# Results accumulated into memory by DMA, h tiles ahead of a numerator, and rests begun between leading products

## The chip, the core and the metric

The kernel runs on one core of a Trainium2 chip. The metric is device time in microseconds for one execution; the time of a kernel is the median of its runs. The profile shows one execution, engine by engine: TensorE (PE, with its weight loads PEld), VectorE (DVE), ScalarE (ACT), GpSimd (POOL) and the DMA queues, whose issuing engines here are SyncE (SP), ScalarE and, in the changed kernel, GpSimd.

## The reference

For each of four batches of 256 tokens with 256 channels, a two-way recurrence, and then a gated feed-forward layer with ternary weights, added to x:

```
decay = exp(-exp(w)) * (0.5 + 0.5*tf);  tf = sigmoid(sum(time_emb))          # per batch and channel
ek = exp(min(k, 30));  ekv = ek * v                                          # k and v are the same input
forward and backward scans over the tokens: a = a*decay + ekv;  b = b*decay + ek
euk = exp(min(u + k, 30))
num = nf + nb - ekv + euk*v;  den = df + db - ek + euk
y = sigmoid(x) * num / max(den, 1e-8) * (0.8 + 0.2*tf)
g = (y @ gate_w.T) * gate_s;  up = (y @ up_w.T) * up_s                       # 256 -> 704
out = x + ((silu(g) * up) @ down_w.T) * down_s                               # 704 -> 256
```

## The kernel before

Channels lie on the partitions: two halves (HC) of 128, with the 256 tokens of a batch along the free dimension. The four batches go through one pipeline, each engine's work written out by hand in program order; semaphores are the only link between engines, so an instruction that waits holds up everything behind it on its engine.

Per batch, VectorE scans forward (`forward`, L395) and backward (`backward`, L404), forms the denominator and the numerator (`sums`, L419 and L422), multiplies the numerator by the gate (`gated`, L429 for batches 0 and 1; GpSimd's L213 for 2 and 3), and then splits the quotient into a leading part and a rest, y_hi and y_lo (`quotient_parts`, L439 to L447). The reciprocal in between is ScalarE's: a logarithm (L289) and an exponential (L293), ahead of which a table is loaded (L354), and behind which the table of the silus is loaded again (L362). TensorE multiplies y_hi and y_lo by the gate and up weights into six PSUM banks, gu0 to gu5 (`gate_up`, L582: 22 matmuls for each part). ScalarE takes a silu of each bank (L302), VectorE multiplies it by up into an h tile (`hidden`, L457), and TensorE multiplies the h tiles by the down weights into the bank dn (`down_whole`, L599). For batch 2 the last two tiles and for batch 3 all tiles are split into h_hi and h_lo first (copies on GpSimd, L240, and ScalarE, L308; differences on VectorE, L466 and L472), and their products run at L614.

`result` on VectorE (L480) scales dn, adds x, and SP stores the sum (L185; the last batch in two halves, L187 on SP and L370 on ScalarE).

The batches overlap: while TensorE does the gate/up and down products of batch b, VectorE scans batch b+1 and b+2. In the loop over b = 1 to 3 (from L526) VectorE does the backward scan of b, its sums, the h tiles of b-1, the forward scan of b+1, and the quotient of b. GpSimd multiplies the exponentials of batches 2 and 3 by k (L202), caps and multiplies the bonus term (L217, L219). A one-element flag (L485) tells TensorE by a branch (L671, L672) which of two copies of the weights to use; the copy with the suffix hi is made by DMA on SP's queue (L176, L182).

The names that the prediction uses: the flag is flag_i; the numerator is in the tile bonus; wd's copy is wd_hi; the h tiles are hdn.

Of the kernel before, what the change touches and what calls it, by code (L numbers as in the profile page):

```python
# [9 lines left out]
P = 128  # L10
B, T, H, COND = 4, 256, 256, 64
INTER = 704
HC = H // P
# [27 lines left out]
def build(nc, x_in, k_in, chan_in, wgu_in, wd_in, out):  # L41
# [5 lines left out]
    with ExitStack() as ctx:  # L47
# [58 lines left out]
        res = sb("res", [P, 2, HC, T])  # L106
# [12 lines left out]
        out_s = [sem("out_stored0"), sem("out_stored1")]  # L119
# [18 lines left out]
        dn_s, res_s = sem("down_ready"), sem("res_ready")  # L138

# [23 lines left out]
        def _(sp):  # L163
# [22 lines left out]
            sp.wait_ge(res_s, HC * (B - 1) + 1)  # L186
            sp.dma_start(out[:, B - 1, 0], res[:, (B - 1) % 2, 0]).then_inc(out_last_s, 16)  # L187
            sp.wait_ge(out_s[0], 16 * (B // 2))
            sp.wait_ge(out_s[1], 16 * (B // 2 - 1))
# [3 lines left out]
        def _(pool):  # L193
# [48 lines left out]

        @block.scalar
        def _(act):
# [64 lines left out]

            def weight_lows(weights, landed, n):  # L310
# [58 lines left out]
            act.wait_ge(res_s, HC * B)  # L369
            act.dma_start(out[:, B - 1, 1], res[:, (B - 1) % 2, 1]).then_inc(out_last_s, 16)  # L370

        @block.vector
        def _(dve):
# [40 lines left out]
            def sums(b):  # L414
# [305 lines left out]
```

## Time and profile before

| | us |
|---|---|
| median of 3 runs (lowest, highest) | 69.97 (69.87, 70.26) |
| profiled execution, device time | 69.49 |
| its span | 67.7 |
| VectorE busy | 57.1 |
| ScalarE busy | 48.5 |
| TensorE busy | 45.6 |
| GpSimd busy | 17.8 |

The span runs from the first to the last event of the profile; device time includes what lies around it. Busy times overlap, so they don't add up to the span. The chain of waits is followed back from the last instruction: at each step to what released it, or to the instruction before it on its engine. Lines such as L457 are lines of the kernel.

### The profile page before, as it was taken

The numbers are of one execution on the slowest core, as the hardware profiler recorded it, in microseconds if no ns is written. First come the engines' busy times: TensorE is split into PE (matmuls) and PEld (weight loads), VectorE is DVE, ScalarE is ACT, GpSimd is POOL, SyncE is SP. The second block draws the span as 40 slices with busy tenths as digits, with TensorE's granted clock in tenths as the row PEclk, the third lists the DMA queues.
The fourth block names the chain that finished last, engine by engine and source line by source line (L and its number), as shares of the span: only waits on it lengthen the run. The fifth ranks groups of instructions, "written<-read, shape, count | busy, mean of one in ns | idle before, by whom it ended". The sixth has DMA issues, their size and how long they took to land.

```text
span 67.7 us, 894 instructions
## 1 busy us (share of the span) xinstructions
PE 45.6 (67%) x284; PEld 39.9 (59%) x284; DVE 57.1 (84%) x90; ACT 48.5 (72%) x84; POOL 17.8 (26%) x26
## 2 busy tenths in 40 slices
PE   0030000009999793999999599999999699998500
PEld 0020000006689692887899488789998499987300
DVE  0028999999999999999999999999999795899900
ACT  3448579999999999999937999800899952934000
POOL 3002000015000005998000799900005200590000
PEclk9999999999999999999999999999999999999985
DMA  0789999999994000000000040000400000000062
GB/s 0 178 186 219 421 406 428 417 353 399 284 409 178 0 10 0 0 0 0 0 5 5 0 165 0 0 0 0 155 0 0 0 0 10 0 0 0 10 229 81
DMA packets 2886, 7.70 MB, mean 114 GB/s; under 512 B 448, under 2 KB 704, under 8 KB 2880
## 3 DMA queue, kind: packets, MB, share of 16 engines
q1 hardware_dynamic: 2592, 7.47, 31.2%
q10 hardware_dynamic: 288, 0.14, 0.7%
q8 instruction: 4, 0.07, 0.4%
q14 instruction: 2, 0.02, 0.1%
HBM read 4.34 MB, written 1.05 MB: 80 GB/s over the span
## 4 chain that ended last, share of the span: by engine, by line
DVE 40%; PE 21%; ACT 18%; issue 7%; DMA 5%; POOL 2%; DVEq 1%
PE gu L582 13%; DVE fwd L395 9%; PE dn L599 8%; DVE ek L404 7%; DVE hdn L457 6%; DMA chan<-chan_in 5%; ACT wjunk L313 4%; DVE res L480 3%; ACT lnd L289 2%; DVE h_lo L466 2%; DVE y_hi L439 2%; DVE den L419 2%; ACT L333 2%; POOL h_hi L240 2%; DVE bonus L422 2%
## 5 line engine op out<-in xcount | busy, mean ns | idle before, releaser
L599 PE MATMUL dn<-hdn,wd 128*128 128x256 f32 (+1 forms) x64 | 14.9, 386 | 2.0 <-DVE hdn L457 2.0
L302 ACT ACTIVATE sg<-gu,gu_scale 128x256 f32<-128x256 f32 (+1 forms) x24 | 10.4, 473 | 7.4 <-PE gu L582 7.4
L599 PEld LDWEIGHTS dn<-hdn,wd 128*128 128x128 f32 (+1 forms) x64 | 11.7, 189 | 4.4 <-DVE hdn L457 1.3
L582 PE MATMUL gu<-y_hi,wgu_hi 128*128 128x256 f32 x84 | 12.0, 301 | 0.5 <-DVE y_hi L439 0.5
L582 PEld LDWEIGHTS gu<-y_hi,wgu_hi 128*128 128x128 f32 x84 | 11.2, 204 | 1.8 <-DVE y_hi L439 0.9
L457 DVE SCALAR_TENSOR_TENSOR hdn<-gu,gu_scale,sg 128x256 f32<-128x256 f32 (+1 forms) x24 | 10.5, 476 | 1.1 <-ACT sg L302 0.9
L565 PE MATMUL gu<-y_hi,wgu 128*128 128x256 f32 x8 | 4.1, 671 | 10.3 <-DVE y_hi L439 10.3
L582 PE MATMUL gu<-y_lo,wgu_hi 128*128 128x256 f32 x88 | 11.0, 280 | 0.0
L582 PEld LDWEIGHTS gu<-y_lo,wgu_hi 128*128 128x128 f32 x88 | 10.6, 188 | 0.0
L395 DVE TENSOR_TENSOR_SCAN fwd<-dk,ek 128x1028 f32<-128x1028 f32 (+1 forms) x5 | 9.4, 1871 | 0.2
L404 DVE TENSOR_TENSOR_SCAN ek<-dk,fwd 128x1028 f32<-128x1028 f32 (+1 forms) x5 | 9.3, 1862 | 0.0
L565 PEld LDWEIGHTS gu<-y_hi,wgu 128*128 128x128 f32 x8 | 2.3, 324 | 10.8 <-issue 10.4
L213 POOL TENSOR_TENSOR bonus<-bonus,th 128x512 f32<-128x512 f32 x2 | 2.6, 1282 | 13.1 <-DVE bonus L422 13.1
L202 POOL TENSOR_TENSOR ek<-ek,k 128x512 f32<-128x512 f32 x2 | 2.4, 1184 | 10.0 <-ACT sg L302 10.0
L219 POOL TENSOR_TENSOR bonus<-euk,k 128x512 f32<-128x512 f32 x2 | 4.6, 2278 | 0.2
L489 DVE TENSOR_SCALAR kc<-k 128x256 f32<-128x256 f32 x2 | 0.5, 288 | 4.1 <-DMA k<-k_in 4.1
L240 POOL TENSOR_SCALAR h_hi<-hdn 128x256 fp32r<-128x256 f32 x4 | 2.4, 608 | 5.6 <-DVE hdn L457 5.4
L362 ACT ACT_TABLE_LOAD x3 | 3.8, 1283 | 0.1
L354 ACT ACT_TABLE_LOAD x3 | 3.8, 1283 | 0.1
L217 POOL TENSOR_SCALAR euk<-euk 128x512 f32<-128x512 f32 x2 | 3.8, 1916 | 0.2
L260 ACT ACTIVATE euk<-k,chan 128x256 f32<-128x256 f32 x8 | 3.6, 492 | 0.0
L658 PE MATMUL dn<-chan,ones 64*128 64x4 f32 x2 | 0.6, 348 | 4.4 <-DMA chan<-chan_in 4.4
(66 smaller groups left out, 72.3 us busy)
## 6 DMA issues: line engine op xcount, KB each, us to landing
wgu<-wgu_in SPq DMA_DIRECT2D x2, 704.0 KB, 7.9
wgu_hi<-wgu SPq DMA_DIRECT2D x2, 704.0 KB, 4.8
k<-k_in SPq DMA_DIRECT2D x4, 256.0 KB, 5.4
x<-x_in SPq DMA_DIRECT2D x4, 256.0 KB, 6.0
wd<-wd_in SPq DMA_DIRECT2D x1, 768.0 KB, 6.2
wd_hi<-wd SPq DMA_DIRECT2D x1, 768.0 KB, 4.1
out<-res SPq DMA_DIRECT2D x3, 256.0 KB, 2.3
out<-res SPq DMA_DIRECT2D x1, 128.0 KB, 2.7
```

Of the source, the lines that this page charges most:

```text
L217: nc.gpsimd.tensor_scalar(euk[:, b], euk[:, b], EXP_CAP, EXP_CAP, ALU.min, ALU.min).then_inc(cap_s, 1)
L219: nc.gpsimd.tensor_tensor(bonus[:, b % 2], euk[:, b], k[:, b], ALU.mult).then_inc(bonus_s, 1)
L240: nc.gpsimd.tensor_scalar(h_hi[:, SPLIT.index(B - 1), j], hdn[:, (B - 1) % 2, j], 1.0, 1.0, ALU.mult, ALU.mult).then_inc(hhi_p, 1)
L302: nc.scalar.activation(sg[0:rows, j], gu[j][0:rows, 0], ACT.Silu, scale=gu_scale[0:rows, b, j:j + 1]).then_inc(sg_s, 1)
L354: act.preload_act_table_set("natural_log_exp_and_others")
L362: act.preload_act_table_set("silu_and_others")
L395: nc.vector.tensor_tensor_scan(flat(fwd, b % 2, c0, c1), dk[:, b, c0 * ROW:c1 * ROW], flat(ek, b, c0, c1), 0.0, ALU.mult, ALU.add).then_in ...
L404: nc.vector.tensor_tensor_scan(flat(ek, b, c0, c1)[:, ::-1], dk[:, b, 1 + c0 * ROW:1 + c1 * ROW][:, ::-1], flat(fwd, b % 2, c0, c1)[:, ::- ...
L457: nc.vector.scalar_tensor_tensor(hdn[0:rows, b % 2, j], up, gu_scale[r0:P, b, NJ + j:NJ + j + 1], sg[0:rows, j], ALU.mult, ALU.mult).then_ ...
L565: nc.tensor.matmul(gu[0][:, s], wgu[:, c, s], y_hi[:, 0, c].bitcast(F32), start=s == 0 and c == 0, stop=False)
L582: last = nc.tensor.matmul(gu[j][:, s], w_gu[:, c, 2 * j + s], as_read(part[:, b % 2, c]), start=first and s == 0 and c == 0, stop=final an ...
L599: last = nc.tensor.matmul(dn[:, c], wd[0:rows, j, c * P:(c + 1) * P], hdn[0:rows, b % 2, j], start=j == 0 and c == 0, stop=j == NF and c = ...
```

## The change

Three parts:

- **Results.** The results of batches 0 to 2 leave VectorE. SP copies x of these batches straight into the output (memory to memory), ahead of wd's copy in its queue. ScalarE scales dn into an SBUF tile (`scale_down`), and GpSimd issues a DMA that adds this tile to the output (`result` on GpSimd, with `accum_op`). Only the last batch's result stays on VectorE. TensorE's `down_whole` now waits for ScalarE's copies where it waited for VectorE's results.
- **Order on VectorE, ScalarE and GpSimd at batch 1.** VectorE does the flag, the denominator, the six h tiles of batch 0, the numerator, the forward scan of batch 2 and then the gate; ScalarE does batch 1's tanh behind the first silus; GpSimd waits for batch 1's numerator only ahead of its bonus product.
- **Order of the last gate/up.** `gate_up_last` starts the rests of batch 3 after the leading products of four of the six tiles.

The core of the diff:

```diff
+            sp.dma_start(out[:, 0:B - 1], x_in[:, 0:B - 1]).then_inc(x_out_s, 16)
             sp.wait_ge(wd_s, 16)
             sp.dma_start(wd_hi[:, :, :].bitcast(F32), wd[:, :, :]).then_inc(wd_hi_s, 16)
+            sp.wait_ge(res_s, 1)
+            sp.dma_start(out[:, B - 1, 0], res[:, 0]).then_inc(out_last_s, 16)
             for b in range(B - 1):
-                sp.wait_ge(res_s, HC * (b + 1))
-                sp.dma_start(out[:, b], res[:, b % 2]).then_inc(out_s[b % 2], 16)
+                sp.wait_ge(sum_s[b], 16)
...
+            def result(b):
+                pool.wait_ge(x_out_s, 16)
+                pool.wait_ge(dscaled_s, HC * (b + 1))
+                pool.dma_start(out[:, b], down_scaled[:, b], accum_op=ALU.add).then_inc(sum_s[b], 16)
+
             def bonuses(b):
...
+                pool.wait_ge(num_s, b)
                 pool.wait_ge(cap_s, b - 1)
...
-                if b == 2:
-                    pool.wait_ge(gated_s, b)
-                else:
-                    gated(b - 1)
+                if b == 3:
+                    gated(2)
                 weigh_values(b)
                 bonuses(b)
+                result(b - 2)
             gated(B - 1)
...
+            result(B - 2)
...
+            def scale_down(b):
+                act.wait_ge(dn_s, b + 1)
+                for c in range(HC):
+                    nc.scalar.activation(down_scaled[:, b, c], dn[:, c], ACT.Copy, scale=col(C_DS + c)).then_inc(dscaled_s, 1)
...
-            tanhs(1)
             for b in range(1, B):
                 for j in range(NJ):
                     silu(b - 1, j)
+                if b == 1:
+                    tanhs(1)
...
+                if b < B - 1:
+                    scale_down(b - 1)
                 act.preload_act_table_set("silu_and_others")
...
             for j in range(NJ):
                 silu(B - 1, j)
+            scale_down(B - 2)
             for j in range(ON_POOL, NJ):
                 h_lead(B - 1, j)
...
+                if b == 1:
+                    weigh(1)
+                    den_sum(1)
+                    for j in range(NJ):
+                        hidden(0, j)
+                    num_sum(1)
+                    forward(2)
+                    gated(1)
...
-            result(B - 2)
-            result(B - 1)
+            result()
...
+            def gate_up_last(w_gu, as_read):
+                pe.wait_ge(yhi_s, B)
+                for j in range(4):
+                    gate_up_tile(y_hi, B - 1, j, w_gu, as_read)
+                pe.wait_ge(ylo_s, B)
+                gate_up_tile(y_lo, B - 1, 0, w_gu, as_read)
+                gate_up_tile(y_hi, B - 1, 4, w_gu, as_read)
+                gate_up_tile(y_lo, B - 1, 1, w_gu, as_read)
+                gate_up_tile(y_hi, B - 1, NF, w_gu, as_read)
+                for j in range(2, NJ):
+                    gate_up_tile(y_lo, B - 1, j, w_gu, as_read)
```

`gate_up_tile` is the body of the old loop over tiles, with its waits; `den_sum` and `num_sum` are the two halves of `sums`. For batches 2 and 3 VectorE's order is as before, without the results.

VectorE's program from batch 1's backward scan (ek written from fwd) to batch 2's, before:

```order
L404 SCALAR_TENSOR_TENSOR ek<-dk,fwd 128x1028
L419 SCALAR_TENSOR_TENSOR den<-euk,ek 128x512
L422 TENSOR_TENSOR bonus<-bonus,ek 128x512
L429 SCALAR_TENSOR_TENSOR bonus<-th,bonus 128x512
L485 TENSOR_SCALAR flag_i<-dn 1x1
L457 SCALAR_TENSOR_TENSOR hdn<-gu,gu_scale,sg 128x256 x5
L457 SCALAR_TENSOR_TENSOR hdn<-gu,gu_scale,sg 64x256
L395 SCALAR_TENSOR_TENSOR fwd<-dk,ek 128x1028
L439 SCALAR_TENSOR_TENSOR y_hi<-rec,bonus 128x512
```

The flag stands behind the sums and the gate, the six h tiles behind the flag. The same stretch now:

```order
L421 SCALAR_TENSOR_TENSOR ek<-dk,fwd 128x1028
L503 TENSOR_SCALAR flag_i<-dn 1x1
L436 SCALAR_TENSOR_TENSOR den<-euk,ek 128x512
L477 SCALAR_TENSOR_TENSOR hdn<-gu,gu_scale,sg 128x256 x5
L477 SCALAR_TENSOR_TENSOR hdn<-gu,gu_scale,sg 64x256
L442 TENSOR_TENSOR bonus<-bonus,ek 128x512
L412 SCALAR_TENSOR_TENSOR fwd<-dk,ek 128x1028
L449 SCALAR_TENSOR_TENSOR bonus<-th,bonus 128x512
L459 SCALAR_TENSOR_TENSOR y_hi<-rec,bonus 128x512
```

The flag and the h tiles have moved ahead of the numerator and the gate; the instructions are the same.

TensorE's program from the down products of batch 2's first four tiles (into dn) through the last gate/up (into gu), before:

```order
L599 MATMUL dn<-hdn,wd 128x256 x8
L582 MATMUL gu<-y_hi,wgu_hi 128x256 x22
L582 MATMUL gu<-y_lo,wgu_hi 128x256 x22
L614 MATMUL dn<-h_hi,wd_hi 128x256 x2
L614 MATMUL dn<-h_lo,wd_hi 128x256 x2
L614 MATMUL dn<-h_hi,wd_hi 128x256 x2
```

All leading products stand ahead of all rests. The same stretch now:

```order
L640 MATMUL dn<-hdn,wd 128x256 x8
L603 MATMUL gu<-y_hi,wgu_hi 128x256 x16
L603 MATMUL gu<-y_lo,wgu_hi 128x256 x4
L603 MATMUL gu<-y_hi,wgu_hi 128x256 x4
L603 MATMUL gu<-y_lo,wgu_hi 128x256 x4
L603 MATMUL gu<-y_hi,wgu_hi 128x256 x2
L603 MATMUL gu<-y_lo,wgu_hi 128x256 x14
L655 MATMUL dn<-h_hi,wd_hi 128x256 x2
```

The rest of tile 0 follows 16 leading products instead of 22, and that of tile 1 stands two tiles' leading products further on; the count of matmuls is unchanged.

## Rows read from the trace of the kernel before

**Rows 1.** The page: its head, and busy time, share and instructions of each engine.

```profile
span 67.7 us, 894 instructions
PE 45.6 (67%) x284; PEld 39.9 (59%) x284; DVE 57.1 (84%) x90; ACT 48.5 (72%) x84; POOL 17.8 (26%) x26
```

**Rows 2.** The chain that ended last, in order of time: start us, us, what.

```profile
26.94 0.21 issue
...
27.39 0.16 issue
...
37.47 0.79 DVE res L480 x2
```

**Rows 3.** Timeline of VectorE: start us, us, engine, line, operation, out<-in, count.

```profile
25.98 2.55 DVE L457 SCALAR_TENSOR_TENSOR hdn<-gu,gu_scale,sg 128x256 f32<-128x256 f32 x6
...
36.78 0.69 DVE L422 TENSOR_TENSOR bonus<-bonus,ek 128x512 f32<-128x512 f32 x1
...
38.17 2.56 DVE L457 SCALAR_TENSOR_TENSOR hdn<-gu,gu_scale,sg 128x256 f32<-128x256 f32 x6
...
43.09 0.69 DVE L439 SCALAR_TENSOR_TENSOR y_hi<-rec,bonus 128x512 fp32r<-128x512 f32 x1
...
55.29 0.69 DVE L447 SCALAR_TENSOR_TENSOR y_lo<-rec,rest 128x512 fp32r<-128x512 f32 x1
...
62.74 0.88 DVE L480 SCALAR_TENSOR_TENSOR res<-dn,chan,x 128x256 f32<-128x256 f32 x2
63.53 0.87 DVE L480 SCALAR_TENSOR_TENSOR res<-gu,chan,x 128x256 f32<-128x256 f32 x2
```

**Rows 4.** Timeline of ScalarE; in brackets the idle time before and its releaser.

```profile
35.91 2.70 ACT L302 ACTIVATE sg<-gu,gu_scale 128x256 f32<-128x256 f32 x6 [1.38 <-PE gu L582]
...
47.70 2.71 ACT L302 ACTIVATE sg<-gu,gu_scale 128x256 f32<-128x256 f32 x6 [3.97 <-PE gu L582]
50.44 1.28 ACT L354 ACT_TABLE_LOAD   x1
...
61.04 0.94 ACT L308 ACTIVATE h_hi<-hdn 128x256 fp32r<-128x256 f32 x2 [1.14 <-DVE hdn L457]
```

**Rows 5.** Timeline of TensorE's matmuls.

```profile
27.00 5.63 PE L599 MATMUL dn<-hdn,wd 128*128 128x256 f32 x24 [1.14 <-DVE hdn L457]
...
38.79 5.61 PE L599 MATMUL dn<-hdn,wd 128*128 128x256 f32 x24 [0.82 <-DVE hdn L457]
...
53.86 2.84 PE L582 MATMUL gu<-y_hi,wgu_hi 128*128 128x256 f32 x22 [0.53 <-DVE y_hi L439]
56.54 2.73 PE L582 MATMUL gu<-y_lo,wgu_hi 128*128 128x256 f32 x22
...
59.57 0.39 PE L614 MATMUL dn<-h_hi,wd_hi 128*128 128x256 f32 x2
...
63.29 0.28 PE L614 MATMUL gu<-h_hi,wd_hi 128*128 128x256 f32 x1
```

**Rows 6.** TensorE's second reading of the flag: ns min/median/max, first and last start us.

```profile
L671 PEldq TENSOR_LOAD <-flag_i x1: 313/313/313, 26.2 to 26.2; - x1
```

**Rows 7.** Timeline of GpSimd.

```profile
29.41 2.53 POOL L219 TENSOR_TENSOR bonus<-euk,k 128x512 f32<-128x512 f32 x1
37.60 1.28 POOL L213 TENSOR_TENSOR bonus<-bonus,th 128x512 f32<-128x512 f32 x1 [5.67 <-DVE bonus L422]
38.83 1.19 POOL L202 TENSOR_TENSOR ek<-ek,k 128x512 f32<-128x512 f32 x1
```

**Rows 8.** A stretch: its us, busy time of each engine, granted clock, DMA share, GB/s.

```profile
20.00:22.00 2.00, 2.00 (x14) 2.00 (x14) 2.00 (x6) 2.00 (x3) 0.00 (x0) 1.00 0.52 212
```

**Rows 9.** DMA issues: out<-in, engine, operation, count, KB each, median us to landing.

```profile
wgu<-wgu_in SPq DMA_DIRECT2D x2, 704.0 KB, 7.9
...
wd_hi<-wd SPq DMA_DIRECT2D x1, 768.0 KB, 4.1
out<-res SPq DMA_DIRECT2D x3, 256.0 KB, 2.3
```

More of the change, by code:

```diff
@@ L118, in build @@
         out_last_s = sem("out_stored_last")
-        out_s = [sem("out_stored0"), sem("out_stored1")]
+        x_out_s, sum_s = sem("x_in_output"), [sem(f"out_accumulated{b}") for b in range(B - 1)]
         zeros_s, ones_s, guard_s = sem("zeros_ready"), sem("ones_ready"), sem("guard_ready")
@@ L366, in _ @@
                 silu(B - 1, j)
+            scale_down(B - 2)
             for j in range(ON_POOL, NJ):
                 h_lead(B - 1, j)
-            act.wait_ge(res_s, HC * B)
-            act.dma_start(out[:, B - 1, 1], res[:, (B - 1) % 2, 1]).then_inc(out_last_s, 16)
+            act.wait_ge(res_s, HC)
+            act.dma_start(out[:, B - 1, 1], res[:, 1]).then_inc(out_last_s, 16)
         @block.vector
@@ L512, in _ @@
             backward(0, 1)
-            sums(0)
+            den_sum(0)
+            num_sum(0)
             gated(0)
@@ L527, in _ @@
                 backward(b)
-                ahead = 3 if b == B - 1 else 0
-                for j in range(ahead):
-                    hidden(b - 1, j)
-                sums(b)
                 if b == 1:
-                    gated(1)
-                    weigh(1)
-                if b == 2:
-                    result(0)
-                for j in range(ahead, NJ):
-                    hidden(b - 1, j)
-                if b + 1 < B:
-                    forward(b + 1)
+                    weigh(1)
[4 more added lines that the diff above has]
+                    forward(2)
+                    gated(1)
+                elif b == 2:
+                    den_sum(2)
+                    num_sum(2)
+                    for j in range(NJ):
+                        hidden(1, j)
+                    forward(3)
+                else:
+                    for j in range(3):
+                        hidden(2, j)
+                    den_sum(3)
+                    num_sum(3)
+                    for j in range(3, NJ):
+                        hidden(2, j)
                 quotient_parts(b)
-                if b == 2:
-                    result(1)
             hidden_rest(B - 2, 0)
@@ L568, in first_bank, with gate_up_tile @@
                         total_lows(0)
-            def gate_up(b, w_gu, as_read):
-                for part, ready in ((y_hi, yhi_s), (y_lo, ylo_s)):
-                    pe.wait_ge(ready, b + 1)
-                    first, final = part is y_hi, part is y_lo
-                    for j in range(1 if b == 0 and first else 0, NJ):
-                        if b >= 1 and first:
-                            pe.wait_ge(hdn_s, NJ * (b - 1) + j + 1)
-                        n = 2 if j < NF else 1
-                        for s in range(n):
-                            for c in range(HC):
-                                last = nc.tensor.matmul(gu[j][:, s], w_gu[:, c, 2 * j + s],
-                                                        as_read(part[:, b % 2, c]),
-                                                        start=first and s == 0 and c == 0,
-                                                        stop=final and s == n - 1 and c == HC - 1)
-                        if final:
-                            last.then_inc(gu_s, 1)
-                    if b == 0 and first:
-                        total_lows(1)
+            def gate_up_tile(part, b, j, w_gu, as_read):
+                first, final = part is y_hi, part is y_lo
+                if b >= 1 and first:
+                    pe.wait_ge(hdn_s, NJ * (b - 1) + j + 1)
+                n = 2 if j < NF else 1
+                for s in range(n):
+                    for c in range(HC):
+                        last = nc.tensor.matmul(gu[j][:, s], w_gu[:, c, 2 * j + s], as_read(part[:, b % 2, c]),
+                                                start=first and s == 0 and c == 0,
+                                                stop=final and s == n - 1 and c == HC - 1)
+                if final:
+                    last.then_inc(gu_s, 1)
@@ new lines, in gate_up @@
+            def gate_up(b, w_gu, as_read):
+                pe.wait_ge(yhi_s, b + 1)
+                for j in range(1 if b == 0 else 0, NJ):
+                    gate_up_tile(y_hi, b, j, w_gu, as_read)
+                if b == 0:
+                    total_lows(1)
+                pe.wait_ge(ylo_s, b + 1)
+                for j in range(NJ):
+                    gate_up_tile(y_lo, b, j, w_gu, as_read)
+            def gate_up_last(w_gu, as_read):
[9 more added lines that the diff above has]
+                    gate_up_tile(y_lo, B - 1, j, w_gu, as_read)
```

24 lines of the change are left out of this document (11 added, 13 removed).

## The prediction

> **What bounds the kernel now.** I read the page first: in a span of 67.7 us VectorE is busy 84%, ScalarE 72%, TensorE 67% [rows 1]. No single engine is full, so the question is which one the end waits for in each stage. The chain of waits answers it [rows 2]. From the first scan of batch 1 until 38.7 us the chain stays on VectorE without a hole but for two stalls (0.21 and 0.16 us, among the h tiles of batch 0). At 38.79 it goes over to TensorE (the 24 down matmuls of batch 1 [rows 5], then gate/up of batch 2), from there through ScalarE's silus, a table load, a logarithm and an exponential to the last batch's y_hi, which releases TensorE's last gate/up at 53.86 [rows 5], and then over TensorE, ScalarE, VectorE and GpSimd in turn to the end. So time taken from VectorE is worth its full price ahead of 38.7 us, little between there and 53 us, and in the tail only what the last results wait for. The timelines of the engines then give durations and slack for each step [rows 3 to 7], the stretch table and the DMA issues the room on the queues [rows 8, 9].
>
> Times below are on the profiled execution: 69.49 us of device time, 1.79 of it outside the span. It lies 0.48 below the median of the runs (69.97), so the forecast is the median plus the change.
>
> **1. The stretch of batch 0's h tiles.** VectorE has the same work as before between the end of batch 1's backward scan and batch 1's y_hi, in another order: flag, den, six h tiles, numerator, scan, gate, where it was den, numerator, gate, flag, six h tiles, scan. What can go are the two stalls on the silus, 0.37 us together [rows 2]. ScalarE's tanh of batch 1 moves behind the silus, so these start about half a microsecond earlier, but the h tiles also start earlier, at about 24.7 instead of 25.98 (numerator and gate, 0.69 each less their overlap, no longer stand ahead [rows 3]), and catch up with silus that TensorE feeds as it goes. I take half: 0.20, with 0 and 0.37 as ends. Nothing new is late: the reciprocal that y_hi needs still comes behind the same two tanhs and six silus on ScalarE, and the forward scan of batch 2 needs GpSimd's product, which starts at the first silu, so earlier too.
>
> The flag is now written about 2 us earlier. TensorE read it at 26.2 and began at 27.00 after 1.14 us of idling [rows 5, 6]; it can now begin at about 26. That is needed in part only: TensorE had its gate/up of batch 1 done 0.82 us before batch 1's first h tile, at 37.97 [rows 5], and with that tile 0.99 earlier (step 2) it must be done by 37.8. So 0.2 of the early start is used, and the rest is room.
>
> **2. Batch 0's result leaves VectorE.** Two instructions, 0.79 us on the chain at 37.47 [rows 2]. They stand straight ahead of batch 1's first h tile, and everything later hangs on that one: -0.79. With step 1, the h tile starts at 38.17 - 0.99 = 37.18 [rows 3]. TensorE is free by then (step 1), and the shift of 0.99 runs down the chain to the last gate/up, 53.86 to 52.87. Four things could stand in its way:
> - Batch 2's y_hi at 43.09 [rows 3] needs the scan of batch 3, which needs GpSimd's gate and product (1.28 + 1.19 us [rows 7]) behind batch 2's numerator. Before, the result stood between numerator and h tiles, and GpSimd had that much room. Now the numerator ends 0.2 earlier, the product at about 39.8, and VectorE wants it at 37.18 + 2.59 = 39.8: a wait of 0 to 0.1, and TensorE does not need that y_hi before about 43.4.
> - ScalarE's two scaled copies of batch 0 stand ahead of the table load for the silus. Nearest row: two copies of 128x256 in 0.94 us [rows 4]. ScalarE idled 1.38 us ahead of those silus [rows 4], and VectorE does not ask for the first of them before 37.2. Cost 0; without that cover 0.94.
> - The copies of batch 1 wait for its down matmuls, which end at 38.79 + 5.61 = 44.40 before [rows 5]. 0.94 and the load's 1.28 [rows 4] give 46.6, against the silus at 47.70 [rows 4]; all three shift together. Room 1.1 us.
> - The result of batch 1 leaves VectorE too (0.79 more), but there VectorE is no longer on the chain: worth nothing.
>
> **3. The order of the last gate/up.** TensorE runs 44 matmuls from 53.86, 22 of them in 2.68 us (the rests start at 56.54), 0.122 each [rows 5]. y_lo is ready at 55.29 + 0.69 = 55.98 [rows 3]. Before, 22 leading products covered this with 0.56 us to spare. Now 16 stand ahead of the first rest: 53.86 + 1.95 = 55.81, which is before y_lo, so TensorE stalls 0.2. Counted in matmuls, tile 0 is complete after 20 instead of 26 (0.73 earlier, less the stall: 0.5), tile 1 after 28 instead of 30 (even), tiles 2 and 3 after 34 and 38 as before, so 0.2 later. VectorE's remainder of the first three tiles waits for GpSimd's third copy and stands behind the fourth h tile; both hang on tiles 2 and 3. So this part costs 0.2. Ends: -0.5, if an early tile 0 were what the tail waits for, and +0.4, if the stall also breaks TensorE's run; I take +0.2, since tiles 2 and 3 decide.
>
> **4. Batch 2's result leaves the end.** VectorE did it from 62.74 and could start the last two results only at 63.53, ending at 64.40 [rows 3]. TensorE's last matmul starts at 63.29 and takes 0.28 [rows 5], so without that work the second of the two could have started at 63.6 and ended at 64.05: -0.35, ends 0 and -0.79. ScalarE takes the work over, as two copies between the last silu and its own two h copies. The down sum of batch 2 ends at 59.57 + 0.39 before [rows 5], now 59.96 - 0.99 + 0.2 = 59.2; plus 0.94, ScalarE is free at 60.1. Its h copy was at 61.04 [rows 4], now wanted at about 60.25. It fits with 0.1 to spare.
>
> **5. The DMAs.** SP's queue gets a copy of three batches of x, 0.77 MB, from memory to memory, ahead of the copy of wd. wd's copy is the last transfer in the queue, and between 20 and 22 us the engines are busy for 0.52 only [rows 8], so I put its landing at 22 at the latest. At a full queue's 400 GB/s or so (212 GB/s at a share of 0.52 [rows 8]) the new transfer adds 1.9 us, so 23.9; if reading and writing the same memory makes it as long as wd's copy took from issue to landing, 4.1 [rows 9], 26.1. TensorE asks for wd's copy at about 25.9 (27.00 less 1.14 idle [rows 5]); with 0.8 us from there to its first matmul, as from 26.2 to 27.00, it would begin at 26.9 in the worse case, 0.1 later than step 1 needs. Cost 0, ends 0 and 0.1. The three stores of results on SP (2.3 us to landing each [rows 9]) go.
>
> GpSimd issues three accumulating transfers of 256 KB. The trace has no such thing. For the issue I bound by GpSimd's own instructions, 1.19 to 2.53 us [rows 7]; for the landing by the plain store's 2.3 from below and the 7.9 of a load on a full queue from above [rows 9]. I take 1.2 and twice 2.3, since an accumulation reads before it writes: 5.8 us. The first two have room: batch 0's is issued at about 34.2, and the next thing behind it on GpSimd, the gate of batch 2, waits for a numerator at 37.3; batch 1's comes at 44 with nothing behind it until 49. The last starts when ScalarE has scaled batch 2, at 60.1 or so, and lands at 65.9. The span now ends 3.3 us after the last result (67.7 less 64.40); shifted, at 66.56. So 5.8 is hidden with 0.6 to spare, and the accumulation decides from 6.4 us on.
>
> A sentence from the Trainium skill bears on that: "DMA: Bandwidth & Descriptors", section "Anatomy of one DMA — SWDGE (gpsimd) path", puts such a transfer at about 2.0 us plus its bytes at 436 GB/s; for 256 KB an estimate of 2.6 us, by which the last accumulation would land at 62.7. No run so far shows it, and the sum would be the same.
>
> **Sum.** -0.20 - 0.79 + 0.20 - 0.35 = -1.14 us: 68.35 on the profiled execution, 68.8 on the median of the runs.
>
> **Rivals.**
> - *The last accumulation ends the kernel.* From 6.4 us between the end of ScalarE's copies and landing it takes over, and from 67.7 - 60.1 = 7.6 the kernel is slower than before. By the upper ends it would be 2.5 + 7.9 = 10.4; midway between 5.8 and 10.4 is 8.1, landing at 68.2, 1.65 behind the 66.56 of the forecast: 70.5. For it: it is the one operation with no row, at the very end, and GpSimd's spans do stretch beside VectorE's (2.53 us for the product at 29.41 [rows 7]). Against it: a plain store of that size takes 2.3. The Trainium skill, "SBUF — State Buffer", section "SBUF: two separate sides", warns that descriptors written by GpSimd wait while VectorE runs an operation in its two-port mode; whether VectorE's work at 60 us is of that kind no row says.
> - *The copy of x holds up TensorE.* If wd's copy lands after 26.0, TensorE's gate/up of batch 1 ends behind the first h tile, and each further microsecond counts in full. At 27, 0.9 beyond my upper end, 1.0 is lost: 69.8, no change. Against it: half of the queue's time from 20 to 22 is free [rows 8].
> - *The issue of an accumulation stops GpSimd.* Batch 0's stands ahead of the gate of batch 2. From 3.1 us (34.2 to 37.3) it delays gate, product, the scan of batch 3 and y_hi; 0.5 more is hidden. At 4.7 us the whole gain is gone: 69.9, no change. Against it: GpSimd's longest instruction here has 2.53.
>
> **How the numbers follow.** Forecast 0.65 (own range 68.2 to 69.5: the ends of steps 1, 3 and 4), last accumulation 0.15, copy of x 0.10, GpSimd stopped 0.10. A difference under 0.5%, 0.35 us, can't be told from none here, so faster means below 69.6. The forecast gives 0.62 of its 0.65 to faster, the copy 0.05, GpSimd 0.03, a mild form of the first rival 0.02: 0.72. Slower is most of the first rival and a little of the others: 0.14. The rest, 0.14, is no change. The range, 68.1 to 70.3, leaves out the heavy half of the first rival and little below.
>
> **What would show it.** In the new profile: the first h tile of batch 1 at about 37.2 on VectorE, the last gate/up at about 52.9, released by y_hi, and y_hi right behind ScalarE's exponential; TensorE waiting about 0.2 for y_lo after 16 leading products; the last result ending near 63.3, and after it only the store. Step 2 is wrong if TensorE, not VectorE, releases that first h tile's matmul; step 3 if GpSimd's third copy comes no later against y_hi than before; step 5 if the last thing waited for is an accumulation, or if TensorE starts batch 0's down matmuls after 27.

## The result and the profile after

The changed kernel takes 70.63 us (median of 4 runs, 70.60 to 70.75) against 69.92 (69.84 to 70.26) for the kernel before, run beside it: 1.0109 times as long, 95% interval 1.0071 to 1.0146. The forecast was 68.8 with a range up to 70.3: the sign was wrong and the time lies outside the range. On the profiled executions it is 70.67 against 69.49, +1.18 where -1.14 was forecast. By the medians the loss is 0.71: the profiled execution of the kernel before lies 0.43 below that median, that of the changed kernel 0.04 above its own. When the changed kernel was run again, one of five executions took 72.75 us, and its ratio there leaves that one out.

The page of the changed kernel, head and busy times, to set against [rows 1]:

```profile
span 68.8 us, 903 instructions
PE 45.4 (66%) x284; PEld 39.4 (57%) x284; DVE 55.8 (81%) x84; ACT 51.0 (74%) x90; POOL 22.7 (33%) x29
```

VectorE lost six instructions and 1.3 us of work, GpSimd gained three instructions and 4.9 us. The three new ones, the issues of the accumulations, take 2.8 us together, so other things on GpSimd became longer: the cap of batch 3 by 2.05 us and the bonus product of batch 2 by 0.66, while that of batch 3 became 0.57 shorter. VectorE's timeline shows where the end was lost first (start us, us, engine, line, operation, out<-in, count; in brackets the idle time before and its releaser):

```profile
24.65 2.57 DVE L477 SCALAR_TENSOR_TENSOR hdn<-gu,gu_scale,sg 128x256 f32<-128x256 f32 x6
27.25 0.69 DVE L442 TENSOR_TENSOR bonus<-bonus,ek 128x512 f32<-128x512 f32 x1
27.86 2.29 DVE L412 TENSOR_TENSOR_SCAN fwd<-dk,ek 128x1028 f32<-128x1028 f32 x1
30.07 1.71 DVE L449 SCALAR_TENSOR_TENSOR bonus<-th,bonus 128x512 f32<-128x512 f32 x1
31.89 0.69 DVE L459 SCALAR_TENSOR_TENSOR y_hi<-rec,bonus 128x512 fp32r<-128x512 f32 x1
32.61 0.69 DVE L462 SCALAR_TENSOR_TENSOR prod<-den,y_hi 128x512 f32<-128x512 f32 x1
...
37.60 0.69 DVE L442 TENSOR_TENSOR bonus<-bonus,ek 128x512 f32<-128x512 f32 x1
38.21 2.56 DVE L477 SCALAR_TENSOR_TENSOR hdn<-gu,gu_scale,sg 128x256 f32<-128x256 f32 x6
...
53.16 0.69 DVE L459 SCALAR_TENSOR_TENSOR y_hi<-rec,bonus 128x512 fp32r<-128x512 f32 x1 [0.81 <-ACT rec L301]
...
60.02 0.96 DVE L486 TENSOR_TENSOR h_lo<-hdn,h_hi 128x768 fp32r<-128x768 f32 x1
...
63.62 0.88 DVE L498 SCALAR_TENSOR_TENSOR res<-gu,chan,x 128x256 f32<-128x256 f32 x2 [0.54 <-PE gu L655]
```

The h tiles of batch 0 do start 1.33 us earlier than in [rows 3]. The gate (L449), a 128x512 instruction like the ones around it, takes 1.71 us where its neighbours take 0.69. So y_hi of batch 1 starts at 31.89. In the kernel before, VectorE's timeline has the gate and this y_hi so:

```profile
25.30 0.69 DVE L429 SCALAR_TENSOR_TENSOR bonus<-th,bonus 128x512 f32<-128x512 f32 x1
...
30.89 0.69 DVE L439 SCALAR_TENSOR_TENSOR y_hi<-rec,bonus 128x512 fp32r<-128x512 f32 x1
```

y_hi is 1.00 later, then. The stretch from there on is shorter than before (no result ahead of the h tiles), and the first h tile of batch 1 starts at 38.21 against 38.17 [rows 3]: everything that step 2 saved was spent on the gate.

GpSimd's timeline says what stood beside the gate, and when the last accumulation was issued:

```profile
28.04 3.19 POOL L227 TENSOR_TENSOR bonus<-euk,k 128x512 f32<-128x512 f32 x1
34.75 1.06 POOL L219 DMA_DIRECT2D out<-down_scaled  x1 [3.52 <-ACT down_scaled L321]
...
40.94 3.97 POOL L223 TENSOR_SCALAR euk<-euk 128x512 f32<-128x512 f32 x1
...
61.78 0.89 POOL L219 DMA_DIRECT2D out<-down_scaled  x1 [0.53 <-ACT down_scaled L321]
```

The product (L227) begins inside the scan at 27.86 and ends at 31.23, 1.1 us after the scan. The gate ends 0.55 us later, at 31.78, as if it had begun to run only there.

TensorE's timeline, to set against [rows 5]:

```profile
26.89 5.63 PE L640 MATMUL dn<-hdn,wd 128*128 128x256 f32 x24 [0.99 <-DVE hdn L477]
...
38.83 5.61 PE L640 MATMUL dn<-hdn,wd 128*128 128x256 f32 x24 [0.75 <-DVE hdn L477]
...
53.90 2.13 PE L603 MATMUL gu<-y_hi,wgu_hi 128*128 128x256 f32 x16 [0.62 <-DVE y_hi L459]
56.08 0.74 PE L603 MATMUL gu<-y_lo,wgu_hi 128*128 128x256 f32 x4
```

Up to the last gate/up the chain is where it was: 53.90 against 53.86.

The rest is lost after the last result. Two stretches of the end, first the changed kernel's (columns as in [rows 8], the last two DMA share and GB/s):

```profile
63.00:64.00 1.00, 0.94 (x6) 0.58 (x5) 0.46 (x2) 0.00 (x0) 0.00 (x0) 1.00 0.89 82
64.00:65.00 1.00, 0.00 (x0) 0.00 (x0) 0.49 (x2) 0.00 (x0) 0.00 (x0) 1.00 1.04 133
65.00:66.00 1.00, 0.00 (x0) 0.00 (x0) 0.00 (x0) 0.00 (x0) 0.00 (x0) 1.00 0.82 225
```

and the same microseconds of the kernel before:

```profile
63.00:64.00 1.00, 0.57 (x4) 0.36 (x4) 1.00 (x4) 0.00 (x0) 0.00 (x0) 1.00 0.00 0
64.00:65.00 1.00, 0.00 (x0) 0.00 (x0) 0.40 (x2) 0.00 (x0) 0.00 (x0) 1.00 0.57 213
65.00:66.00 1.00, 0.00 (x0) 0.00 (x0) 0.00 (x0) 0.00 (x0) 0.00 (x0) 0.75 0.56 190
```

The DMA engines are full at 64 to 65 us while they move 133 GB/s; before, a share of 0.57 moved 213. The DMA issues of the changed kernel (KB each, median us from issue to landing; compare [rows 9]) name the transfers:

```profile
out<-x_in SPq DMA_DIRECT2D x1, 768.0 KB, 9.2
wd_hi<-wd SPq DMA_DIRECT2D x1, 768.0 KB, 8.0
out<-down_scaled POOLq DMA_DIRECT2D x3, 256.0 KB, 4.8
out<-res SPq DMA_DIRECT2D x1, 128.0 KB, 2.3
out<-res ACTq DMA_DIRECT2D x1, 128.0 KB, 3.8
```

The last half result goes out on ScalarE's queue, issued at 64.53 (64.43 before), and lands 3.8 us later; before it took 2.8:

```profile
out<-res ACTq DMA_DIRECT2D x1, 128.0 KB, 2.8
```

Those are +0.1 and +1.0, and the span grew by 1.1. In the traces of two experiments below that have no accumulation (the last gate/up alone and the order at batch 1 alone, both in the kernel before) this store took 3.1 and 3.3. So of the 1.0 some 0.3 to 0.5 can belong to this one execution of the kernel before, about as much as lies between +1.18 here and 0.71 by the medians. What SP waits for at the end gives the order of the landings:

```profile
SPq L190 <- DMA out<-down_scaled: 2.1, 1, 2.1
SPq L191 <- DMA out<-res: 1.7, 1, 1.7
```

SP waits for the accumulation first, and 1.7 us more for the store. The accumulation landed at 66.6 and did not end the kernel; the store behind it did.

### The profile page after: what moved, and what is told of

Read it like the earlier page. It is cut to its first block, busy times and chain, and to the rows that moved or that the text cites. A ratio compares the mean times of both kernels' runs of the same rounds, so it can differ in the third digit from the quotient of the medians.

```text
span 68.8 us, 903 instructions
## 1 busy us (share of the span) xinstructions
PE 45.4 (66%) x284; PEld 39.4 (57%) x284; DVE 55.8 (81%) x84; ACT 51.0 (74%) x90; POOL 22.7 (33%) x29
## 4 chain that ended last, share of the span: by engine, by line
DVE 41%; PE 20%; ACT 19%; issue 6%; DMA 5%; DVEq 1%; POOL 1%; ACTq 0%
PE gu L603 11%; DVE fwd L412 9%; PE dn L640 8%; DVE ek L421 7%; DVE hdn L477 6%; DMA chan<-chan_in 5%; ACT wjunk L326 4%; DVE h_lo L486 2%; DVE bonus L449 2%; ACT lnd L297 2%; DVE prod L462 2%; DVE y_hi L459 2%; DVE rest L465 2%; DVE bonus L442 2%; ACT L346 2%
## 5 line engine op out<-in xcount | busy, mean ns | idle before, releaser
L603 PEld LDWEIGHTS gu<-y_hi,wgu_hi 128*128 128x128 f32 x84 | 10.7, 194 | 2.0 <-DVE y_hi L459 1.5
L603 PE MATMUL gu<-y_lo,wgu_hi 128*128 128x256 f32 x88 | 11.5, 282 | 0.0
L223 POOL TENSOR_SCALAR euk<-euk 128x512 f32<-128x512 f32 x2 | 5.9, 2954 | 0.2
L227 POOL TENSOR_TENSOR bonus<-euk,k 128x512 f32<-128x512 f32 x2 | 4.7, 2326 | 0.3
L219 POOL DMA_DIRECT2D out<-down_scaled x3 | 2.8, 949 | 4.1 <-ACT down_scaled L321 4.1
L321 ACT ACTIVATE down_scaled<-dn,chan 128x256 f32<-128x256 f32 x6 | 2.5, 468 | 2.0 <-PE dn L640 1.9
```

The costliest lines, as they stand in the source:

```text
L219: pool.dma_start(out[:, b], down_scaled[:, b], accum_op=ALU.add).then_inc(sum_s[b], 16)
L603: last = nc.tensor.matmul(gu[j][:, s], w_gu[:, c, 2 * j + s], as_read(part[:, b % 2, c]), start=first and s == 0 and c == 0, stop=final an ...
```

## The experiments

Theory A, formed from these two traces: (1) GpSimd's product and VectorE's gate both read two tiles in SBUF and can't run at once; the new order puts the gate right behind the scan, where the product, itself held by the scan, is due. (2) The last accumulation lands in time, but its load on the DMA engines delays the last store by about 1 us. (3) The order of the last gate/up costs 0.2 to 0.4. The rivals stand in each expectation.

**Without the collision.** GpSimd's product of batch 2 waits until VectorE has done the gate:

```diff
                 pool.wait_ge(num_s, b)
+                if b == 2:
+                    pool.wait_ge(gated_s, 2)
                 pool.wait_ge(cap_s, b - 1)
```

> Changed kernel, with GpSimd's product of batch 2 (28.04 to 31.23, two inputs from SBUF) waiting for VectorE's gate of batch 1. Theory A: the gate took 1.71 us instead of 0.69 because that product ran and held the gate back. Then the gate takes 0.7 again, batch 1's y_hi starts at 30.8 instead of 31.9, batch 1's first h tile at 37.2 to 37.4 instead of 38.2, and the time falls by 0.6 to 0.9, to 69.7 to 70.0 (TensorE's gate/up of batch 1 ends near 37.9 and caps the gain). Rival B: the gate is slow for a reason of its own at this place (its input was just written by ScalarE): it still takes 1.7, and the time stays at 70.6.

Measured: 70.27, 1.0073 times the kernel before (1.0036 to 1.0111). VectorE's timeline of this kernel:

```profile
30.05 0.67 DVE L451 SCALAR_TENSOR_TENSOR bonus<-th,bonus 128x512 f32<-128x512 f32 x1
30.83 0.69 DVE L461 SCALAR_TENSOR_TENSOR y_hi<-rec,bonus 128x512 fp32r<-128x512 f32 x1
31.55 1.13 DVE L464 SCALAR_TENSOR_TENSOR prod<-den,y_hi 128x512 f32<-128x512 f32 x1
```

GpSimd's:

```profile
30.85 1.28 POOL L229 TENSOR_TENSOR bonus<-euk,k 128x512 f32<-128x512 f32 x1 [2.98 <-DVE bonus L451]
```

The gate is back at 0.67 and the product at 1.28, so both had held each other. Now the product meets y_hi and prod. y_hi, whose other input rec lies in PSUM, keeps its 0.69; prod, with two inputs in SBUF, is held until 32.13, when the product ends, and takes 1.13. Of 1.06 won at y_hi, 0.62 is left at the first h tile of batch 1 (37.59). TensorE takes half of that again: in this run it began batch 0's down products only at 27.66, since wd's copy was issued at 19.24 and landed 7.5 us later, at about 26.7 (26.05 in the changed kernel), and it had none of its idle time left ahead of batch 1's at 38.52. That copy lands before the edit has any effect (the product would have started at 28.0), so its lateness belongs to this execution and not to the edit. So part (1) holds. The gain is smaller than the 0.6 to 0.9 expected: in the trace the hold moved to the next instruction with two such inputs, and the late copy took more.

**Without the last accumulation.** It is left out, so batch 2's output stays x:

```diff
-            for b in range(B - 1):
+            for b in range(B - 2):
                 sp.wait_ge(sum_s[b], 16)
...
-            result(B - 2)
```

> Changed kernel without the accumulating transfer of batch 2 (batch 2's output stays x). Theory A: the last store on ScalarE's queue takes 3.8 us to landing instead of 2.8 because the last accumulation still occupies the DMA engines (share 0.8 to 1.0 from 63 to 66 us). Then the store takes 2.8 again and the time falls by 1.0, to 69.6. Rival B: the store is late for another reason (the two half stores, or memory still writing); it stays at 3.8 and the time at 70.6.

Measured: 69.27, 0.9941 (0.9911 to 0.9971). The last results start at 63.61, as in the changed kernel, but the last store now lands in 2.4 us, less than the 2.8 expected, and the span is 67.4:

```profile
out<-res ACTq DMA_DIRECT2D x1, 128.0 KB, 2.4
```

The 1.4 us lie wholly behind the last result.

**Half of it.** Is it the number of transfers or what they load on the engines? Half of the last accumulation, 128 KB, is issued in the same place; the other half of batch 2's output stays x:

```diff
-            result(B - 2)
+            pool.wait_ge(x_out_s, 16)
+            pool.wait_ge(dscaled_s, HC * (B - 1))
+            pool.dma_start(out[:, B - 2, 0], down_scaled[:, B - 2, 0], accum_op=ALU.add).then_inc(sum_s[B - 2], 16)
```

> Changed kernel with only half of the last accumulating transfer (128 KB; the second half of batch 2's output stays x). Theory A: the last store is late because the accumulation still fills the DMA engines, so the delay goes with its bytes: the store takes about 3.1 to landing (3.8 to 4.1 with 256 KB, 2.4 with none), and the time lies half-way, 0.5 to 0.8 below the changed kernel. Rival B: it is the presence of an accumulation, whatever its size: the store stays at 3.8 or more.

Measured: 69.64, 1.0005 (0.9971 to 1.0039). Its accumulation lands in 3.2 us and its last store in 2.8, a little less than the 3.1 expected, and between 2.4 with none and 3.8 with all:

```profile
out<-res ACTq DMA_DIRECT2D x1, 128.0 KB, 2.8
```

The DMA queues from 61 to 69 us (packets, MB, share of 16 engines), first of the changed kernel, q0 being the accumulation, q1 and q10 the two stores:

```profile
q0 software_dynamic: 144, 0.26, 27.5%
q1 hardware_dynamic: 144, 0.13, 5.1%
q10 hardware_dynamic: 144, 0.13, 4.8%
```

and of this kernel:

```profile
q0 software_dynamic: 144, 0.13, 14.1%
```

The packets are the same 144, the bytes and the engines' time are half. So the delay follows the size of the accumulation, and the rival, its presence whatever its size, falls. What in the size does it is not separated: half the bytes load the engines less and are also done sooner, at about 64.8 instead of 66.6. And the load is not the whole of it: in the changed kernel q10 moves 75 of its 144 packets between 65 and 66 us and 60 between 66 and 67, where without the accumulation it moves 135 between 65 and 66; yet from 66 on no packet of the accumulation runs, and the engines are busy for 0.27 only. Byte for byte, an accumulation costs the DMA engines 2.7 times what a store costs (27.5 over 0.26 against 5.1 over 0.13).

**The old order of the last gate/up**, in the changed kernel:

```diff
-                gate_up_last(w_gu, as_read)
+                gate_up(3, w_gu, as_read)
```

> Changed kernel with the order of the last gate/up as before (all leading products, then all rests). Theory A: the new order costs 0.3 to 0.4, a stall of 0.23 for y_lo and a broken run; VectorE's remainder of the first three tiles then starts 6.5 us after batch 3's y_hi instead of 6.86, and the last result ends 0.35 earlier. The time falls by 0.35, to 70.3, or by less if the last accumulation still runs when the stores go. Rival B: the early first tile is worth something in the tail: no change or up to 0.4 slower.

Measured: 70.53, 1.0115 (1.0072 to 1.0159), which can't be told from the changed kernel. In its profile the difference of the first three tiles starts at 59.64 instead of 60.02 and the last results at 63.23 instead of 63.62, but the store takes 3.9 us. Its span is 68.5. The order costs 0.39 up to the last result. In the profiled execution 0.3 of that reaches the end of the span; the median shows none of it, so what it costs in time stays open here.

**The new order of the last gate/up**, alone in the kernel before:

```diff
-                gate_up(3, w_gu, as_read)
+                last_gate_up(w_gu, as_read)
```

> The order of the last gate/up alone, on the kernel before. Theory A: TensorE stalls 0.2 for y_lo and once more at the restart, tiles 2 and 3 come 0.3 to 0.35 later, the last result with them: 0.2 to 0.4 slower than before. Rival B: an early first tile helps the tail: no change or faster.

Measured: 69.90, 1.002 (0.9991 to 1.0049), which can't be told from no change. In the trace the last results start at 63.82 instead of 63.53, with the first rest at 56.00 after 16 leading products from 53.82. The direction is that of step 3; the size, 0.2 to 0.4, is below what the times can show.

**The copy of x behind wd's copy**, in the changed kernel:

```diff
-            sp.dma_start(out[:, 0:B - 1], x_in[:, 0:B - 1]).then_inc(x_out_s, 16)
             sp.wait_ge(wd_s, 16)
             sp.dma_start(wd_hi[:, :, :].bitcast(F32), wd[:, :, :]).then_inc(wd_hi_s, 16)
+            sp.dma_start(out[:, 0:B - 1], x_in[:, 0:B - 1]).then_inc(x_out_s, 16)
```

> Changed kernel with the copy of x into the output behind wd's copy in SP's queue instead of ahead. wd's copy lands near 22 instead of 26.05, and TensorE begins batch 0's down products at about 26.0 instead of 26.89. Theory A: this start is not what the time hangs on, as TensorE waits for batch 1's y_hi (31.9) before its next gate/up: no change, 70.6 within 0.15. Rival B: the late weights hold TensorE up: the time falls by 0.5 or more.

Measured: 70.8, 1.0168 (1.0109 to 1.0227): no gain. TensorE's timeline shows why:

```profile
25.67 5.54 PE L640 MATMUL dn<-hdn,wd 128*128 128x256 f32 x24
32.55 2.84 PE L603 MATMUL gu<-y_hi,wgu_hi 128*128 128x256 f32 x22 [1.34 <-DVE y_hi L459]
```

wd's copy lands in 4.7 us instead of 8.0 and TensorE begins 1.2 us earlier, only to wait 1.34 us for the y_hi that the gate delays. In the changed kernel the copy costs nothing because something else is later.

**The changed kernel once more**, beside the next three:

> The changed kernel itself, beside the others of this group on one chip: 1.1% slower than before, as at first.

Measured: 70.75 (median of 5 runs, 70.47 to 72.75), 1.0119 (1.0067 to 1.0171). The loss repeats.

**The results alone.** Accumulated results as in the changed kernel, with the old order at batch 1 and the old last gate/up:

```diff
-                    weigh(1)
                     den_sum(1)
-                    for j in range(NJ):
-                        hidden(0, j)
                     num_sum(1)
-                    forward(2)
                     gated(1)
+                    weigh(1)
+                    for j in range(NJ):
+                        hidden(0, j)
+                    forward(2)
...
-                gate_up_last(w_gu, as_read)
+                gate_up(3, w_gu, as_read)
```

> The results part alone: the changed kernel with the orders of batch 1 and of the last gate/up as before. Theory A (three separate costs: the gate held up by GpSimd's product 1.0, the last gate/up 0.35, the last accumulation on the store 1.0 to 1.4): the gate takes 0.69 again and batch 1's first h tile starts near 37.4, but the late copy of wd lets TensorE begin its down products only near 38.4; the last result ends 0.6 to 0.9 earlier than in the changed kernel, the last store still takes 3.8 to 4.1. Against before: 0.2 to 0.6 slower, 0.5 to 0.8 faster than the changed kernel. Rival B (the results part itself costs what was lost, and the orders nothing): as slow as the changed kernel.

Measured: 69.64, 0.9978 (0.9953 to 1.0003), better than the 0.2 to 0.6 slower that was expected, and not to be told from the kernel before. The gate takes 0.69 and the first h tile of batch 1 starts 0.74 earlier than in the kernel before; that gain reaches the last result, where the end adds to it:

```profile
25.34 0.69 DVE L449 SCALAR_TENSOR_TENSOR bonus<-th,bonus 128x512 f32<-128x512 f32 x1
...
37.43 2.56 DVE L477 SCALAR_TENSOR_TENSOR hdn<-gu,gu_scale,sg 128x256 f32<-128x256 f32 x6
...
62.46 0.88 DVE L498 SCALAR_TENSOR_TENSOR res<-gu,chan,x 128x256 f32<-128x256 f32 x2 [0.54 <-PE gu L655]
```

The last results are 1.07 earlier than [rows 3]. The last store then takes 3.9 us instead of 2.8, and the whole 1.07 is given back. Steps 2 and 4 are real; the last accumulation eats them.

**The order at batch 1 alone**, in the kernel before: the h tiles of batch 0 ahead of the numerator, scan and gate, with GpSimd's and ScalarE's part of it and the plain results:

```diff
+                    weigh(1)
+                    den_sum(1)
+                    for j in range(NJ):
+                        hidden(0, j)
+                    num_sum(1)
+                    forward(2)
+                    gated(1)
+                    quotient_parts(1)
...
+                pool.wait_ge(num_s, b)
                 pool.wait_ge(cap_s, b - 1)
```

> The order at batch 1 alone, on the kernel before (VectorE's h tiles ahead of the numerator, ScalarE's tanh later, GpSimd's changed waits; results stay on VectorE). Theory A: GpSimd's product overlaps the scan and holds up the gate: the gate takes 1.7, batch 1's y_hi starts at 31.9 instead of 30.9, batch 1's first h tile at 39.0, and the time rises by 0.7 to 1.0. Rival B: the order is harmless and the gate was slow because of another part: no change.

Measured: 70.74, 1.0126 (1.0064 to 1.0188). VectorE's timeline:

```profile
30.10 1.70 DVE L431 SCALAR_TENSOR_TENSOR bonus<-th,bonus 128x512 f32<-128x512 f32 x1
```

GpSimd's:

```profile
28.05 3.19 POOL L220 TENSOR_TENSOR bonus<-euk,k 128x512 f32<-128x512 f32 x1 [0.18 <-DVE bonus L424]
```

The collision is there without any accumulation, with the same durations, and costs 0.94 us in time. This part by itself makes the kernel slower.

**What is left when both causes go.** The results of batches 0 and 1 are accumulated; batch 2's goes back to VectorE and a plain store; the old order at batch 1 stays, with only the flag moved ahead of the denominator; the copy of x (two batches now) stands behind wd's; the last gate/up is the old one:

```diff
             sp.dma_start(wd_hi[:, :, :].bitcast(F32), wd[:, :, :]).then_inc(wd_hi_s, 16)
+            sp.dma_start(out[:, 0:B - 2], x_in[:, 0:B - 2]).then_inc(x_out_s, 16)
+            sp.wait_ge(res_s, HC)
+            sp.dma_start(out[:, B - 2], res[:, 0]).then_inc(sum_s[B - 2], 16)
...
-            result()
+            result(B - 2)
+            result(B - 1)
```

> A version from the findings: results of batches 0 and 1 accumulated as in the changed kernel, batch 2's and 3's on VectorE with plain stores as before, both orders as before except the flag, which stays ahead of the denominator, and the copy of x (two batches) behind wd's copy. Theory A: batch 1's first h tile at 37.4 and TensorE's down products with it, y_hi of batch 3 0.75 earlier than before, the last store at 2.8 us: 0.6 to 0.9 faster than before. Rival B (the chain from TensorE on does not follow VectorE): within 0.3 of before.

Measured: 68.77, 0.9845 (0.9799 to 0.9892): faster than both kernels, and by a little more than the 0.6 to 0.9 expected. In its profile y_hi of batch 1 starts at 30.86, the first h tile of batch 1 at 37.35, the last results at 62.68, and the last store lands in 2.9 us.

**Batch 2's x added by GpSimd.** On top of that kernel, ScalarE scales batch 2 and GpSimd adds x from SBUF, ahead of a plain store; VectorE is free of it, as step 4 wanted:

```diff
+            pool.wait_ge(dscaled_s, HC * (B - 1))
+            pool.wait_ge(x_in_s[B - 2], 16)
+            nc.gpsimd.tensor_tensor(res[:, 0], down_scaled[:, B - 2], x[:, B - 2], ALU.add).then_inc(added_s, 1)
...
-            result(B - 2)
             result(B - 1)
```

> The two-accumulation version with batch 2's result taken from VectorE's tail in another way: ScalarE scales, GpSimd adds x (two inputs from SBUF, 1.2 us), SP stores plainly. Theory A (while GpSimd reads SBUF for an operation, VectorE's operations with two SBUF inputs wait, and the other way round): the add starts near 60.2, so VectorE's remainder of tiles 3 and 4, wanted at 60.7, waits until about 61.4; the last results end 0.3 to 0.5 later than in the two-accumulation version, and so does the kernel. Rival B (no such hold): the last results start 0.2 earlier, and the kernel is 0.2 faster than that version.

Measured: 68.78, 0.9864 (0.9831 to 0.9897), the same as the kernel without it: the hold came, the 0.3 to 0.5 that it was expected to cost did not. GpSimd's timeline:

```profile
60.15 1.29 POOL L254 TENSOR_TENSOR res<-down_scaled,x 128x512 f32<-128x512 f32 x1
```

VectorE's:

```profile
60.78 1.20 DVE L490 TENSOR_TENSOR h_lo<-hdn,h_hi 128x512 fp32r<-128x512 f32 x1
```

GpSimd's sum ends at 61.44 and the difference, 0.69 without it, ends 0.54 after that: the same hold as that of batch 1's gate, at another place. The last results start 0.30 later (62.98), but batch 2's store now leaves ahead of the last ones, which land in 2.0 and 2.7 us.

**The same, with the sum behind VectorE's last difference.** Batch 2's store moves behind the last half's in SP's queue as well:

```diff
+            pool.wait_ge(htl_s, len(SPLIT))
             nc.gpsimd.tensor_tensor(res[:, 0], down_scaled[:, B - 2], x[:, B - 2], ALU.add).then_inc(added_s, 1)
```

> The same with GpSimd's add waiting for VectorE's last difference (61.85), when VectorE has only results to do, which take one input from SBUF. Theory A: no hold; the last results start at about 62.5 instead of 62.68; the add ends near 63.1 and its store lands before the last half store: 0.1 to 0.3 faster than the two-accumulation version, 1.1 to 1.4 faster than before. Rival B: the store of batch 2, issued at 63.2, meets the last half stores and nothing is gained.

Measured: 69.41, 0.9958 (0.9937 to 0.9978), slower than both of the last two kernels; rival B was right. The hold is gone (0.69) and the last results start at 62.43, but the sum starts only at 62.06 and ends at 63.34. Batch 2's store is issued at 63.37 and lands last, 3.7 us later. A hold of half a microsecond was cheaper than a store at the end.

## Why the prediction was wrong

From -1.14 to +1.18 there are 2.32 us to account for; step 1 was out by 1.02, the store behind step 5 by 1.0, steps 3 and 4 by 0.13 and 0.07, and 0.1 lies around the span and in rounding. This is the account of two executions; as said above, up to half a microsecond of it may be theirs and not the kernels'.

**Step 1 failed**: "Nothing new is late". Forecast -0.20, measured +0.82: y_hi of batch 1 is 1.00 later, and prod behind it, now free of GpSimd, 0.17 shorter (0.69 instead of 0.86). The step counted VectorE's instructions and the arrival of their inputs. Of GpSimd it noted only the product with k that the scan needs (L202), which starts earlier; of the bonus product two instructions behind it, which now meets the gate, it said nothing. It did not ask what GpSimd reads beside the moved gate. The row was there: [rows 7] gives the bonus product 2.53 us, and the prediction saw that it stretches beside VectorE, but used it only to price the accumulations. Behind the gate, with no scan beside it, it takes 1.28. By the same reading the scan held it in the kernel before as well, and VectorE had y_hi at 30.89 just there, with one input in PSUM. The collision is shown by the gate's row with and without the wait, and by the order alone in the kernel before. Even without the collision the stalls of 0.37 gave nearly nothing: with the wait, y_hi starts at 30.83, 0.06 earlier than before.

The Trainium skill, "SBUF — State Buffer", section "Who interferes with whom", says that a VectorE instruction with two inputs in SBUF contends with a GpSimd instruction that reads SBUF. The traces agree: gate 0.69 to 1.71, prod 0.69 to 1.13, the difference 0.69 to 1.20, and y_hi with one such input unmoved at 0.69. One pair does not: a cap that starts ahead of a scan ran beside it with neither slowed (last section), and there the measurement decides. The prediction drew on that page for the descriptors alone. By this rule the gate would have waited for the bonus product; since GpSimd's other products take 1.19 and 1.28 [rows 7], that would have been a rival of about 1 us.

**Step 2 was right**: -0.79 forecast, -0.78 on the way from the numerator of batch 2 to the first h tile (37.60 to 38.21, 36.78 to 38.17 before). The results alone show it down to the last gate/up. In the changed kernel step 1 used it up. The copies on ScalarE were hidden, as forecast.

**Step 3** had its sign and mechanism: the first rest at 56.08, right behind y_lo (55.33 + 0.69), after 16 leading products. Its size was 0.33 instead of 0.20, inside its upper end of 0.4: 0.23 of stall, and the rest lost when TensorE restarts (worked out as what remains, not shown by itself).

**Step 4** gave -0.28 instead of -0.35 (difference of the first three tiles to last results: 3.60 us, 3.88 before). The last results now wait 0.54 us for TensorE.

**Step 5 failed**: "hidden with 0.6 to spare". The landing itself was well estimated: 5.4 us from the end of ScalarE's copies (61.23 to 66.6) where 5.8 was forecast and 6.4 was the limit. The step treated a transfer that lands ahead of the end as free. It shares the DMA engines with the store that does set the end, and that store went from 2.8 to 3.8 us; 2.4 with no accumulation, 2.8 with half. That the accumulation delays it is shown; how, only in part. The first rival, an accumulation that lands last, names a time close to the measured one (70.5), but by a mechanism that did not happen: its nearness is luck. And the signs by which the prediction would have called step 5 wrong stayed away (the last wait is not for an accumulation, and TensorE began at 26.89), though the step was wrong.

The Trainium skill, "DMA: Bandwidth & Descriptors", section "Anatomy of one DMA — SWDGE (gpsimd) path", puts a transfer at about 2.0 us plus its bytes at 436 GB/s, an estimate of 2.6 us for 256 KB. The accumulating transfers here landed in 4.8: the measurement decides, and the prediction's own term, taken from the rows, was nearer.

The copy of x was mis-sized as well: wd's copy landed 8.0 us after its issue, at about 26.05, the upper end. TensorE began at 26.89, and nothing was lost in the changed kernel, but the run with the gate's wait shows it as the next limit. The rival of a stopped GpSimd fell: the issues took 0.89 to 1.06 us. The forecast's own range of 68.2 to 69.5 does not come out of its steps: their ends add up to 67.5 to 69.6, and the measured time lies above both.

## What to carry to other kernels

Before an instruction of VectorE with two inputs in SBUF is moved, look at what GpSimd reads in the stretch where it will stand; a GpSimd duration that differs between two places of the same trace is the sign. A transfer that lands before the end is not free when the store that sets the end needs the same DMA engines, so price its share of them too. When a change bundles a gain with two losses, time each part by itself: here two of the three accumulations, with the copy of x moved back and the flag moved ahead, were worth 1.0 us, and the whole cost 0.7.

## What was unexpected of the hardware

- The hold works both ways between the products and VectorE's instructions with two inputs in SBUF, and can be long. GpSimd's product took 3.19 us behind a scan against 1.28 free of it. The cap of batch 3, with one input, took 3.97 us in the changed kernel, where it started at 40.94, just behind VectorE's scan:

```profile
40.88 2.30 DVE L412 TENSOR_TENSOR_SCAN fwd<-dk,ek 128x1028 f32<-128x1028 f32 x1
```

  In the kernel before it started 0.66 ahead of the scan and took 1.92 (GpSimd's timeline):

```profile
40.10 1.92 POOL L217 TENSOR_SCALAR euk<-euk 128x512 f32<-128x512 f32 x1
```

  and the scan took as long as ever (VectorE's):

```profile
40.76 2.30 DVE L395 TENSOR_TENSOR_SCAN fwd<-dk,ek 128x1028 f32<-128x1028 f32 x1
```

  So with the cap ahead neither was slowed, and with the cap behind it took 2.05 longer. The other traces agree: 1.92 where the cap starts ahead of this scan (the order at batch 1 alone), 3.96 or 3.97 where it starts 0.06 behind it (the gate's wait, the results alone, the two-accumulation kernel and the two built on it). Which comes first seems to decide; no run changed that alone.
- An accumulation of 256 KB took 0.89 to 1.06 us of GpSimd to issue, landed 4.8 us later, and cost 2.7 times a store's DMA time for each byte.
- The copy of 768 KB from memory to memory landed 9.2 us after its issue, and the transfer behind it in 8.0 us instead of 4.1.
- The last store landed 1.7 us after the accumulation, though issued only 2.8 us behind it and half its size. The engines were busy for 0.27 only between 66 and 67 us. Why the store needed that long after the accumulation was out of the way stays open.
